# Moving weight loads between the DMA queues of SP, ScalarE and POOL in a fused mixer and ternary FFN

## The chip, the cores and the metric

The program runs on all 8 cores of one Trainium2 chip. Each core works on one of the 8 sequences and holds its own copy of the work on the weights; nothing is passed between cores. The metric is the device time in microseconds (us) of the slowest core; less is better.

## What is computed

One layer: a gated convolution mixer and a feed-forward network (FFN) with ternary weights and 8-bit activations, each behind a layer norm and with its input added. The sequence is 4096 positions of 1024 features, the inner widths are 2048 and 4096.

```python
def attn(x, W_in, conv_w, conv_b, W_out):
    h = einsum('bld,df->blf', x, W_in)
    a, g = split(h, 2, axis=-1)
    h = a * sigmoid(g)
    y = silu(causal_conv4_per_channel(h, conv_w) + conv_b)
    return einsum('blf,fd->bld', y, W_out)

def weight_quant(w):
    scale = 1.0 / clip(mean(abs(w)), 1e-05)
    return clip(round(w * scale), -1.0, 1.0) / scale

def act_quant(x):
    scale = 127.0 / clip(max(abs(x), axis=-1, keepdims=True), 1e-05)
    return clip(round(x * scale), -128.0, 127.0) / scale

def bitlinear(x, w):
    return einsum('bsi,oi->bso', act_quant(x), weight_quant(w))

x = x + attn(layernorm(x), W_in, conv_w, conv_b, W_out)
n = layernorm(x)
x = x + bitlinear(silu(bitlinear(n, w_gate)) * bitlinear(n, w_up), w_down)
```

## The kernel before

A core holds its sequence with features on the partitions and takes it in 8 tiles of 512 positions (t = 0 to 7). A tile runs a layer norm, a mixer and an FFN. Weights stream through one buffer, `arena`, that has two slots for each kind of slab, so one slab is loaded while the other is used.

*Mixer* (`tile_mixer_main`). 16 slabs of `w_in`, each with a high and a low bf16 half, give 48 matmuls per slab (L853 to L855), and then 8 slabs of `w_out` (L916 to L918). In tile 0 the halves are made from the float32 weights on the fly (`wi_split`, `wo_split`) and written to DRAM as `win_hi`, `win_lo`, `wout_hi`, `wout_lo`. Later tiles load them back: `wi_dma` issues four DMAs per `w_in` slab (two of `win_hi`, two of `win_lo`), and as the two of a pair write the same buffer, the second waits until the first has landed. Tile 1 does this on POOL's queue, tiles 2 to 7 on SP's. From tile 2 on the first two slabs are loaded during the FFN of the tile before.

*FFN* (`ffn`). A loop over 32 blocks makes gate and up (L618, L620), two blocks from one slab (a gate piece g and an up piece u). For each block VectorE scales the gate (L630), ScalarE takes its sigmoid (L633), VectorE multiplies (L635, L637) and keeps a running maximum (L646, L651). Then `amax_dance` turns the maxima into a row, which a small DMA on ScalarE's queue writes to `r_am`, and a second loop of 32 blocks multiplies by the down weights: VectorE quantises (L697, L698), and eight matmuls follow (L708), again two blocks per slab.

In tile 0 the ternary weights do not exist yet, and `wg_quant_slab` and `wd_quant_slab` make them while they are used. A piece is loaded in float32 into a staging buffer (`c2buf` for g and u, `xnl` and `xnh` in turn for the down slabs), ScalarE multiplies by the scale and rounds (L531, L551), VectorE clips to -1..1 into `arena` (L534, L555), and SP stores the result to DRAM (`wgq`, `wuq`, `wdq`) for tiles 1 to 7, which load it on POOL's queue.

What sets the order: all code is written out in one program order, and each engine's queue takes its own instructions in that order. A helper puts a semaphore wait in front of an instruction where data or a buffer asks for one, and leaves a wait out that the same queue has already passed; a wait holds all that stands behind it in that queue. All DMAs are issued from one line, L240, and all waits from L66. A DMA also waits for an earlier one on the same semaphore; SP has six semaphores in turn, POOL four, ScalarE two. In the FFN loops the call for the slab after next stands behind the odd block's matmuls, ahead of that block's work on VectorE and ScalarE.

Of the kernel before, what the change touches and what calls it, by code (L numbers as in the profile page):

```python
# [81 lines left out]
def build_program(n_tiles=8):  # L82
# [107 lines left out]
    qS = _Q("S", sS, 1, thS)  # L190
    qG = _Q("G", sG, 1, thG)
    qSY = _Q("SY", None, 1, thSY)
    dqSY = [_Q("dSY%d" % i, sdSY[i], 16, None) for i in range(6)]
    dqSC = [_Q("dSC%d" % i, sdSC[i], 16, None) for i in range(2)]
    dqG = [_Q("dG%d" % i, sdG[i], 16, None) for i in range(4)]
# [34 lines left out]
    def dma(q, dqp, dst_ap, src_ap, ins, outs):  # L230
        if dqp is dqSY:
            key = "SY"
        elif dqp is dqSC:
            key = "SC"
        else:
            key = "G"
        i = rot[key][0]
        rot[key][0] = (i + 1) % len(dqp)
        return cx.op(q, ins, outs,
                     lambda e, d=dst_ap, s=src_ap: e.dma_start(out=d, in_=s),  # L240
                     dq=dqp[i])
# [193 lines left out]
    def wi_dma(g, q=None, dq=None):  # L435
        slot = g % 2
        for (dst_off, src_dram, bslab) in (
                (WIH[slot], win_hi, b_wih[slot]),
                (WIL[slot], win_lo, b_wil[slot])):
            for (blk, coloff) in ((0, g * 128), (1, INNER + g * 128)):  # L440
                src = bass.AP(src_dram, coloff,
                              [[F, 128], [F * 128, DC], [1, 128]])
                dst = bass.AP(arena, dst_off + blk * 128,
                              [[16384, 128], [256, DC], [1, 128]])
                dma(q or qSY, dq or dqSY, dst, src, [b_dwin], [bslab])

    def wo_dma(sl, q=None, dq=None):
        slot = sl % 2
        for (dst_off, src_dram, bslab) in (
                (WOH[slot], wout_hi, b_woh[slot]),  # L450
                (WOL[slot], wout_lo, b_wol[slot])):
            src = bass.AP(src_dram, sl * 2 * 128 * D,
                          [[D, 128], [D * 128, 2], [1, D]])
            dst = bass.AP(arena, dst_off, [[16384, 128], [1024, 2], [1, D]])
            dma(q or qSY, dq or dqSY, dst, src, [b_dwout], [bslab])
# [62 lines left out]
    def wg_quant_slab(m):  # L518
        for (key, src_dram, dst_dram, off, bslab, b_stg, stg_off) in (
                ("g", wgT, wgq, WIH[m % 2], b_wih[m % 2], b_stg_g, 0),  # L520
                ("u", wuT, wuq, WIL[m % 2], b_wil[m % 2], b_stg_u, 2048)):
            srcap = bass.AP(src_dram, 2 * m * 128,
                            [[FF, 128], [FF * 128, DC], [1, 256]])
            dst_in = bass.AP(c2buf, stg_off, [[4096, 128], [256, DC], [1, 256]])
            dma(qSY, dqSY, dst_in, srcap, [], [b_stg])
            in_ap = c2buf[:, stg_off:stg_off + 2048]
            qi_ap = c2I[:, stg_off:stg_off + 2048]
            slot_ap = arena[:, off:off + 2048]
            cx.op(qS, [b_swp3[key]], [b_stg],
                  lambda e, in_ap=in_ap, qi_ap=qi_ap, key=key:  # L530
                  e.activation(qi_ap, in_ap, AF.Copy, scale=swp3[key][:]))  # L531
            cx.op(qV, [b_stg], [bslab],
                  lambda e, qi_ap=qi_ap, slot_ap=slot_ap:
                  e.tensor_scalar(slot_ap, qi_ap, -1.0, 1.0, Alu.max, Alu.min))  # L534
            dq_ap = bass.AP(dst_dram, 2 * m * 128,
                            [[FF, 128], [FF * 128, DC], [1, 256]])
            sl_ap = bass.AP(arena, off, [[16384, 128], [256, DC], [1, 256]])
            dma(qSY, dqSY, dq_ap, sl_ap, [bslab], [b_dram_q[key]])

    def wd_quant_slab(m):  # L540
        b_stg = b_stg_d[m % 2]
        stgF = xnlF if m % 2 == 0 else xnhF
        stgI = xnlI if m % 2 == 0 else xnhI
        slot = m % 2
        srcap = bass.AP(wdT, 2 * m * 128 * D, [[D, 128], [D * 128, 2], [1, D]])
        dst_in = bass.AP(stgF, 0, [[2048, 128], [1024, 2], [1, D]])
        dma(qSY, dqSY, dst_in, srcap, [], [b_stg])
        slot_ap = arena[:, WOH[slot]:WOH[slot] + 2048]
        cx.op(qS, [b_swp3["d"]], [b_stg],
              lambda e, stgF=stgF, stgI=stgI:  # L550
              e.activation(stgI[:, 0:2048], stgF[:, 0:2048], AF.Copy,  # L551
                           scale=swp3["d"][:]))
        cx.op(qV, [b_stg], [b_woh[slot]],
              lambda e, stgI=stgI, slot_ap=slot_ap:
              e.tensor_scalar(slot_ap, stgI[:, 0:2048], -1.0, 1.0,  # L555
                              Alu.max, Alu.min))
        dq_ap = bass.AP(wdq, 2 * m * 128 * D, [[D, 128], [D * 128, 2], [1, D]])
        sl_ap = bass.AP(arena, WOH[slot], [[16384, 128], [1024, 2], [1, D]])
        dma(qSY, dqSY, dq_ap, sl_ap, [b_woh[slot]], [b_dram_q["d"], b_dwd[m]])
# [266 lines left out]
        return gu, dn  # L826

    def tile_mixer_main(t, skip_slabs=False):
        if t == 0:
            wi_fn, wo_fn = wi_split, wo_split  # L830
        elif t == 1:
            wi_fn = lambda g: wi_dma(g, qG, dqG)
            wo_fn = lambda s: wo_dma(s, qG, dqG)
        else:
            wi_fn, wo_fn = wi_dma, wo_dma
        if not skip_slabs:
            wi_fn(0)
            wi_fn(1)
        for g in range(NA):
# [43 lines left out]
            for k in range(1, 4):  # L883
                cx.op(qV, [b_glu, b_consts, buf_o], [buf_c],
                      lambda e, g=g, k=k, ct=cur_t, ot=oth_t:
# [103 lines left out]
    for t in range(n_tiles):  # L989
        if t == 0:  # L990
            tile_mixer_main(0)
            quant_pass1(("g",))
            quant_rows("g")
            quant_pass1(("u",))
            quant_rows("u")
            quant_pass1(("d",))
            quant_rows("d")
            f2 = [(qV, qV.count), (qT, qT.count), (qS, qS.count)]
            for sq_ in list(dqG) + list(dqSC):
                if sq_.count:  # L1000
                    f2.append((sq_, sq_.count))
            b_p.r.extend(f2)
            tile_ffn(0)
        else:
            if t == 1:
                tile_mixer_pre(t)
            tile_mixer_main(t, skip_slabs=(t >= 2))
            tile_ffn(t, pre_next=(t < n_tiles - 1))
# [67 lines left out]
```

How the kernel before makes its waits and increments, by code:

```python
    def op(self, q, ins, outs, fn, dq=None):  # L47
# [8 lines left out]
                deps.append(b.w)  # L56
            deps.extend(b.r)
        need = {}
        for (tq, cnt) in deps:
            if need.get(tq.name, (None, 0))[1] < cnt:
                need[tq.name] = (tq, cnt)
        for (tq, cnt) in need.values():
            key = (q.name, tq.name)
            if self.known.get(key, 0) < cnt:
                sem = tq.sem
                q.thunks.append(lambda e, sem=sem, cnt=cnt: e.wait_ge(sem, cnt))
                self.known[key] = cnt
        tq = dq if dq is not None else q
        sem, step = tq.sem, tq.step
        q.thunks.append(lambda e, fn=fn, sem=sem, step=step:
                        fn(e).then_inc(sem, step))
        tq.count += tq.step
        c = (tq, tq.count)
        for b in ins:
# [7 lines left out]
def build_program(n_tiles=8):  # L82
# [919 lines left out]
            b_p.r.extend(f2)  # L1002
            tile_ffn(0)
        else:
            if t == 1:
                tile_mixer_pre(t)
            tile_mixer_main(t, skip_slabs=(t >= 2))
            tile_ffn(t, pre_next=(t < n_tiles - 1))
    for i, sq_ in enumerate(dqSY):
        if sq_.count:
            thSY.append(lambda e, s=sq_.sem, c=sq_.count: e.wait_ge(s, c))
    for i, sq_ in enumerate(dqG):
        if sq_.count:
            thG.append(lambda e, s=sq_.sem, c=sq_.count: e.wait_ge(s, c))
    for i, sq_ in enumerate(dqSC):
        if sq_.count:
            thS.append(lambda e, s=sq_.sem, c=sq_.count: e.wait_ge(s, c))
    with nc.Block() as block:
        @block.tensor
```

## Time and profile before

| what | us |
|---|---|
| median of 3 runs | 6273.15 |
| the three runs | 6123.0, 6273.15, 6372.4 |
| the profiled execution | 6132.25 |
| its span on the slowest core (core 0) | 6130.3 |
| its spans on the other cores | 6064.6 to 6114.2 |

The profile is of one execution on its slowest core. Between the span, from the first to the last instruction, and the time of that execution lie 2 us. PE is TensorE's matmuls, PEld its weight loads, DVE VectorE, ACT ScalarE, POOL GpSimd and SP the engine that only issues DMAs; a name with q (SPq, ACTq) is the queue of that engine, where its DMAs are issued. A number such as L531 is a line of the kernel above. What a row shows of a DMA on SPq or ACTq is its issue, not the transfer. Matmul ends are modelled, so starts are the safer numbers there.

### The profile page before, as it was taken

Reading aid. Unit: us, or ns where it says so; the run is one execution under the profiler, and the core shown is the slowest. Engines: PE = TensorE matmul, PEld = TensorE weight load, DVE = VectorE, ACT = ScalarE, POOL = GpSimd, SP = SyncE. Lnnn points to the kernel's source line nnn. Section 1 sums busy time; section 2 is a strip of 40 time slices with the busy share of each in tenths; the row PEclk is TensorE's granted clock in tenths of the full one; section 3 lists DMA queues with packets and bytes.
Section 4 is the critical chain, followed back from the end, with each engine's and each line's share of the span. In section 5 each row is a group of like instructions: output and inputs, shape, how many; then the busy total and the mean of one; then the engine's idle time right before and its main releaser. Section 6 shows DMA issues by size and latency. Waiting matters only on the chain.

```text
span 6130.3 us, 51228 instructions; the slowest of 8 cores (6064.6 to 6130.3 us)
## 1 busy us (share of the span) xinstructions
PE 4362.9 (71%) x16790; PEld 1652.0 (27%) x16790; DVE 2787.6 (45%) x4382; ACT 604.1 (10%) x696; POOL 364.6 (6%) x458
## 2 busy tenths in 40 slices
PE   4567663435686779776986689668966886789866
PEld 1221000111232224222332233123322332334222
DVE  3330004443532664267416752575346634764175
ACT  0112211221000101000000000010001000100010
POOL 0000000000120100011000100010001000100011
PEclk7888866677888899888997899789979997978788
DMA  3434322444122234223431333133313341334122
GB/s 90 102 109 153 137 96 79 136 143 146 50 78 69 83 102 99 75 69 97 95 98 48 96 98 102 48 93 102 103 47 97 99 108 42 105 88 97 48 76 90
DMA packets 689440, 565.46 MB, mean 92 GB/s; under 512 B 478176, under 2 KB 576544, under 8 KB 685088
## 3 DMA queue, kind: packets, MB, share of 16 engines
q1 hardware_dynamic: 553120, 285.29, 16.9%
q0 software_dynamic: 60416, 234.91, 12.8%
q10 hardware_dynamic: 75648, 41.98, 2.4%
q8 instruction: 143, 2.34, 0.2%
q14 instruction: 113, 0.93, 0.1%
HBM read 494.97 MB, written 67.11 MB: 92 GB/s over the span
## 4 chain that ended last, share of the span: by engine, by line
PE 48%; DVE 22%; DMA 14%; issue 9%; ACT 6%; DVEq 1%; ACTq 0%; SPq 0%; POOL 0%; POOLq 0%
PE pb L853 6%; PE pb L854 6%; PE pb L855 6%; PE pb L916 4%; PE pb L708 4%; PE pb L918 4%; PE pb L917 4%; PE pb L341 3%; PE pb L618 2%; PE pb L620 2%; DMA c2buf<-wuT 2%; DMA win_hi<-arena 2%; DMA c2buf<-wgT 2%; DVE dsc L635 2%; DVE sg L630 2%
## 5 line engine op out<-in xcount | busy, mean ns | idle before, releaser
L853 PE MATMUL pb<-xnh,arena 128*128 128x512 bf16 x2048 | 820.4, 401 | 294.9 <-DVE glu L872 120.7
L618 PE MATMUL pb<-xnh,arena 128*128 128x512 bf16 x1920 | 760.9, 396 | 327.7 <-DVE ybig L637 199.5
L854 PE MATMUL pb<-xnl,arena 128*128 128x512 bf16 x2048 | 819.2, 400 | 0.0
L855 PE MATMUL pb<-xnh,arena 128*128 128x512 bf16 x2048 | 815.8, 398 | 0.0
L620 PE MATMUL pb<-xnh,arena 128*128 128x512 bf16 x1920 | 758.2, 395 | 0.0
L708 PE MATMUL pb<-qring,arena 128*128 128x512 bf16 x2048 | 525.4, 403 | 160.4 <-DVE qring L698 103.8
L916 PE MATMUL pb<-ybig,arena 128*128 128x512 bf16 x1024 | 400.9, 392 | 99.6 <-DVE ybig L900 81.5
L872 DVE TENSOR_TENSOR glu<-pb,sigb 128x512 f32<-128x512 f32 x128 | 88.6, 692 | 730.5 <-ACT sigb L868 730.4
L917 PE MATMUL pb<-ybig,arena 128*128 128x512 bf16 x1024 | 400.8, 391 | 0.0
L918 PE MATMUL pb<-ybig,arena 128*128 128x512 bf16 x1024 | 400.0, 391 | 0.0
L618 PEld LDWEIGHTS pb<-xnh,arena 128*128 128x128 bf16 x1920 | 194.2, 101 | 653.1 <-issue 463.6
L853 PEld LDWEIGHTS pb<-xnh,arena 128*128 128x128 bf16 x2048 | 208.5, 102 | 592.1 <-issue 403.6
L341 PE MATMUL pb<-p_buf,ones 128*1 128x512 f32 x384 | 257.1, 759 | 137.5 <-ACT p_buf L332 111.6
L926 DVE TENSOR_TENSOR xrbuf<-pb,xbuf 128x512 f32<-128x512 f32 x64 | 44.3, 692 | 669.8 <-PE pb L918 663.6
L708 PEld LDWEIGHTS pb<-qring,arena 128*128 128x128 bf16 x2048 | 190.3, 101 | 493.9 <-issue 340.6
L886 DVE SCALAR_TENSOR_TENSOR yact<-glu,convw_s,yact 128x512 f32<-128x512 f32 x384 | 288.5, 751 | 40.5 <-DVE yact L878 0.5
L240 POOL DMA_DIRECT2D arena<-wgq x112 | 98.9, 883 | 3252.6 <-PE pb L604 1246.3
L635 DVE TENSOR_TENSOR dsc<-sg,sgs 128x512 f32<-128x512 f32 x256 | 177.3, 693 | 244.6 <-ACT sgs L633 244.6
L855 PEld LDWEIGHTS pb<-xnh,arena 128*128 128x128 bf16 x2048 | 209.3, 102 | 270.2 <-issue 73.4
L854 PEld LDWEIGHTS pb<-xnl,arena 128*128 128x128 bf16 x2048 | 208.1, 102 | 256.1 <-issue 66.0
L633 ACT ACTIVATE sgs<-sg 128x512 f32<-128x512 f32 x256 | 161.2, 630 | 1045.3 <-DVE sg L630 1045.2
L620 PEld LDWEIGHTS pb<-xnh,arena 128*128 128x128 bf16 x1920 | 193.6, 101 | 227.2 <-issue 38.3
(158 smaller groups left out, 3994.1 us busy)
## 6 DMA issues: line engine op xcount, KB each, us to landing
arena<-wgq POOLq DMA_DIRECT2D x112, 512.0 KB, 4.9
arena<-wuq POOLq DMA_DIRECT2D x112, 512.0 KB, 5.8
arena<-wdq POOLq DMA_DIRECT2D x112, 512.0 KB, 4.0
arena<-win_hi SPq DMA_DIRECT2D x192, 256.0 KB, 3.3
arena<-win_lo SPq DMA_DIRECT2D x192, 256.0 KB, 3.7
arena<-wout_hi SPq DMA_DIRECT2D x48, 512.0 KB, 4.1
arena<-wout_lo SPq DMA_DIRECT2D x48, 512.0 KB, 4.9
xbuf<-xT SPq DMA_DIRECT2D x8, 2048.0 KB, 7.8
```

Source lines behind the costliest of these rows:

```text
L341: e.matmul(pb[bank][0:1, 0:512], ones4[:, 0:1], wt[:, sl * 512:(sl + 1) * 512], start=st, stop=last))
L618: e.matmul(pb[gb][:], lg, rq, start=(c == 0), stop=(c == DC - 1))
L620: last = e.matmul(pb[ub][:], lu, rq, start=(c == 0), stop=(c == DC - 1))
L635: e.tensor_tensor(dsc[:], sg2[:], sgs[:], Alu.mult))
L708: last = e.matmul(pb[d][:], lw, qring[:, h * T:(h + 1) * T], start=(o == 0), stop=(o == NO - 1))
L853: e.matmul(pb[bank][:], lh, rh, start=(c == 0), stop=False)
L854: e.matmul(pb[bank][:], lh, rl, start=False, stop=False)
L855: last = e.matmul(pb[bank][:], ll, rh, start=False, stop=(c == DC - 1))
L886: e.scalar_tensor_tensor(ct, glu[:, k:k + T], convw[:, 4 * g + k:4 * g + k + 1], ot, Alu.mult, Alu.add))
L916: e.matmul(pb[d][:], lh, rh, start=(f_ == 0), stop=False)
L917: e.matmul(pb[d][:], lh, rl, start=False, stop=False)
L918: last = e.matmul(pb[d][:], ll, rh, start=False, stop=(f_ == NA - 1))
```

## The change

The loads of the float32 pieces in FFN tile 0 are issued from ScalarE's queue with its two DMA semaphores instead of SP's with six; the stores stay on SP. The mixer of tile 1 loads its weights on SP's queue, as tiles 2 to 7 do, instead of POOL's.

```diff
@@ wg_quant_slab
-            dma(qSY, dqSY, dst_in, srcap, [], [b_stg])
+            dma(qS, dqSC, dst_in, srcap, [], [b_stg])
@@ wd_quant_slab
-        dma(qSY, dqSY, dst_in, srcap, [], [b_stg])
+        dma(qS, dqSC, dst_in, srcap, [], [b_stg])
@@ tile_mixer_main
-        if t == 0:
-            wi_fn, wo_fn = wi_split, wo_split
-        elif t == 1:
-            wi_fn = lambda g: wi_dma(g, qG, dqG)
-            wo_fn = lambda s: wo_dma(s, qG, dqG)
-        else:
-            wi_fn, wo_fn = wi_dma, wo_dma
+        wi_fn = wi_split if t == 0 else wi_dma
+        wo_fn = wo_split if t == 0 else wo_dma
```

ScalarE's queue in the gate/up loop of FFN tile 0, one slab cycle before (the rows show what an instruction writes and reads, and the semaphores it waits for: sV VectorE, sS ScalarE, sdSY a DMA of SP, sdSC a DMA of ScalarE):

```order
L633 ACTIVATE sgs<-sg 128x512 [waits sV,sS] x2
L531 ACTIVATE c2buf<-c2buf,swp_g 128x2048 [waits sdSY2]
L531 ACTIVATE c2buf<-c2buf,swp_u 128x2048 [waits sdSY4]
L633 ACTIVATE sgs<-sg 128x512 [waits sV,sS] x2
L531 ACTIVATE c2buf<-c2buf,swp_g 128x2048 [waits sdSY0]
```

The same place now:

```order
L633 ACTIVATE sgs<-sg 128x512 [waits sV,sS] x2
L240 DMA c2buf<-wgT 128x8x256
L531 ACTIVATE c2buf<-c2buf,swp_g 128x2048 [waits sdSC1]
L240 DMA c2buf<-wuT 128x8x256
L531 ACTIVATE c2buf<-c2buf,swp_u 128x2048 [waits sdSC0]
L633 ACTIVATE sgs<-sg 128x512 [waits sV,sS] x2
```

Both loads of a slab now stand in ScalarE's queue, each directly ahead of the quantisation that waits for it and behind the two sigmoids, and they have no wait of their own left.

SP's queue in the gate/up loop, before, with its waits; loads and stores alternate:

```order
L240 DMA wgq<-arena 128x8x256 [waits sdSY1,sV,sdSY3]
L240 DMA c2buf<-wuT 128x8x256 [waits sdSY2,sS]
L240 DMA wuq<-arena 128x8x256 [waits sV,sdSY5]
L240 DMA c2buf<-wgT 128x8x256 [waits sdSY4,sS]
L240 DMA wgq<-arena 128x8x256 [waits sV,sdSY1]
```

SP's queue now, from the last g store of FFN tile 0 to the first slabs of mixer tile 1 (`outT` is the store of tile 0's output):

```order
L240 DMA wgq<-arena 128x8x256
L240 DMA wuq<-arena 128x8x256
L240 DMA wdq<-arena 128x2x1024 x16
L240 DMA outT<-c2buf 128x8x512
L240 DMA arena<-win_hi 128x8x128 x2
L240 DMA arena<-win_lo 128x8x128 x2
```

The loads are gone from between the stores, and tile 1's `w_in` slabs, which stood at the head of POOL's queue behind nothing of this FFN, now stand behind the output store on SP.

## Rows read from the trace of the kernel before

**Rows 1.** Page, part 4: shares of the chain that ended last, by engine.
```profile
PE 48%; DVE 22%; DMA 14%; issue 9%; ACT 6%; DVEq 1%; ACTq 0%; SPq 0%; POOL 0%; POOLq 0%
```
**Rows 2.** Four windows: us, busy PE, PEld, DVE, ACT, POOL, clock, DMA share, GB/s.
```profile
990.20:1347.00 356.80, 140.82 (x464) 51.03 (x464) 129.88 (x167) 82.33 (x60) 0.00 (x0) 0.67 0.48 140
1394.00:1546.00 152.00, 84.28 (x256) 27.38 (x256) 51.17 (x77) 28.02 (x14) 0.00 (x0) 0.81 0.44 148
1606.00:1822.70 216.70, 183.88 (x768) 78.61 (x768) 82.58 (x150) 19.69 (x31) 53.13 (x60) 0.90 0.29 78
2273.80:2460.60 186.80, 171.97 (x768) 75.52 (x768) 90.96 (x164) 18.41 (x30) 1.77 (x2) 0.97 0.44 107
```
**Rows 3.** Timeline, gate/up loop, FFN tile 0: start, length (us), instruction [idle before <-releaser].
```profile
1134.08 0.48 SPq L240 DMA_DIRECT2D c2buf<-wuT  x1
...
1142.03 2.00 ACT L531 ACTIVATE c2buf<-c2buf,swp_u 128x2048 int32<-128x2048 f32 x1 [10.07 <-DMA c2buf<-wuT]
...
1145.56 0.37 SPq L240 DMA_DIRECT2D wuq<-arena  x1
1146.08 0.48 SPq L240 DMA_DIRECT2D c2buf<-wgT  x1
...
1150.74 0.63 ACT L633 ACTIVATE sgs<-sg 128x512 f32<-128x512 f32 x1 [3.93 <-DVE sg L630]
...
1153.33 2.00 ACT L531 ACTIVATE c2buf<-c2buf,swp_g 128x2048 int32<-128x2048 f32 x1 [1.96 <-DMA c2buf<-wgT]
```
**Rows 4.** Tile c2buf: count, ns min/median/max, first and last start (us).
```profile
L240 SPq DMA_DIRECT2D c2buf<-wgT x16: 368/477/702, 990.2 to 1325.2; - x16
L531 ACT ACTIVATE c2buf<-c2buf,swp_g x16: 2001/2002/2006, 995.5 to 1332.1; 128x2048 int32<-128x2048 f32 x16
...
L531 ACT ACTIVATE c2buf<-c2buf,swp_u x16: 2001/2001/2002, 1006.3 to 1343.1; 128x2048 int32<-128x2048 f32 x16
```
**Rows 5.** Timeline between the gate/up loop and the down loop, FFN tile 0.
```profile
1365.53 0.63 ACT L633 ACTIVATE sgs<-sg 128x512 f32<-128x512 f32 x1 [3.93 <-DVE sg L630]
1366.06 1.99 ACT L551 ACTIVATE xnl<-xnl,swp_d 128x2048 int32<-128x2048 f32 x1
...
1369.25 1.22 DVE L555 TENSOR_SCALAR arena<-xnl 128x2048 bf16<-128x2048 int32 x1
...
1371.38 0.37 SPq L240 DMA_DIRECT2D xnh<-wdT  x1
...
1379.74 0.68 DVE L658 TENSOR_TENSOR r_t<-r_am,r_ru 1x512 f32<-1x512 f32 x1 [6.49 <-DMA r_am<-a]
...
1381.55 2.00 ACT L551 ACTIVATE xnh<-xnh,swp_d 128x2048 int32<-128x2048 f32 x1 [13.49 <-DMA xnh<-wdT]
```
**Rows 6.** Timeline of a slab cycle of the down loop, and two blocks later on.
```profile
1441.14 1.23 DVE L555 TENSOR_SCALAR arena<-xnl 128x2048 bf16<-128x2048 int32 x1 [6.26 <-ACT xnl L551]
...
1443.02 0.37 SPq L240 DMA_DIRECT2D xnh<-wdT  x1
...
1443.76 2.80 PE L708 MATMUL pb<-qring,arena 128*128 128x512 bf16 x8 [4.50 <-DVE qring L698]
...
1446.71 2.51 PE L708 MATMUL pb<-qring,arena 128*128 128x512 bf16 x8
...
1451.21 1.23 DVE L555 TENSOR_SCALAR arena<-xnh 128x2048 bf16<-128x2048 int32 x1 [6.37 <-ACT xnh L551]
...
1541.32 1.89 PE L708 MATMUL pb<-qring,arena 128*128 128x512 bf16 x8 [0.15 <-PE pb L708]
```
**Rows 7.** Timeline of POOL in mixer tile 1: a pair of w_in loads.
```profile
1619.92 0.88 POOL L240 DMA_DIRECT2D arena<-win_hi  x1 [237.82 <-PE pb L855]
1624.13 0.88 POOL L240 DMA_DIRECT2D arena<-win_hi  x1 [3.33 <-DMA arena<-win_hi]
```
**Rows 8.** Timeline of SP in mixer tile 2: pairs of w_in loads, merged.
```profile
2286.41 7.12 SPq L240 DMA_DIRECT2D arena<-win_hi  x2
...
2315.73 3.43 SPq L240 DMA_DIRECT2D arena<-win_hi  x2
```

## The prediction

> **What bounds the kernel now.** I read the chain of waits first, to learn whether transfers are on the path at all: DMA ends 14% of it [rows 1]. Then a table of four stretches [rows 2], because the change touches only FFN tile 0 and mixer tile 1. In the first two (gate/up and down loops of FFN tile 0) TensorE is busy 141 of 357 us and 84 of 152 us, and no other engine is nearer to full: nothing is at its peak, so a chain of waits must set the pace. In the third (the w_in loop of mixer tile 1) 768 matmuls take 216.7 us; in the fourth, the same loop in tile 2, the same 768 take 186.8 us.
>
> The chain of FFN tile 0 is read from one slab cycle in time order [rows 3]. SP issues the load of a u piece at 1134.08; ScalarE quantises it at 1142.03; VectorE clips it; SP issues its store at 1145.56 and only then the next g load, at 1146.08, though that load's buffer had long been free: SP is in order and the store waited for the clip. The g load ends in ScalarE's work at 1153.33, 7.25 us after its issue. The very first load, with no store ahead of it, needs 995.5 - 990.2 = 5.3 us [rows 4]. A cycle (one g and one u piece) takes (1343.1 - 1006.3) / 15 = 22.45 us [rows 4]. The down loop has the same form: load 1443.02, ScalarE some 6 us later, clip 1451.21, 10.07 us after the clip before it [rows 6].
>
> **The change, part by part.** All sums are against the profiled execution, 6132.25 us. It lies near the lowest of the runs (6123.0) and 141 us under their median, so the forecast is for an execution of that kind.
>
> *Gate/up loop of FFN tile 0.* 32 loads move from SP to ScalarE's queue; the 32 stores stay on SP. SP then holds nothing but stores, and a load waits for no store. But on ScalarE a load stands behind what comes before it in program order: two sigmoids, then g load, g quantisation, u load, u quantisation. So the g load loses its head start: before, it went out 4.05 us after the u quantisation began (1142.03 to 1146.08); now it goes out behind the second sigmoid, 8.71 us after (1150.74) [rows 3]. In return the u load goes out right behind the g quantisation instead of behind its clip and store.
>
> What the trace does not show is whether a DMA behind an ACTIVATE goes out when that ACTIVATE starts or when it ends. The nearest row speaks for the start: the quantisation at 1366.06 begins 0.10 us before the sigmoid at 1365.53 (0.63 us long) is over, so ScalarE's queue had already gone past the running sigmoid [rows 5]. I take the start, and keep the end as the other bound (a rival below). The Trainium skill (Perfetto Trace Analysis, Per-engine timelines) says that the sequencer pushes a ScalarE instruction into a wait queue and is then free to decode the next one; by that too the DMA goes out early, with the same sum, and no row here shows a DMA behind a running ACTIVATE.
>
> New cycle: 8.7 to the sigmoid, 0.1, 5.3 for the g load, which is alone (the u store went out 5 us earlier), 0.1, and 5.6 for the u load: the g store now follows it after 2.0 + 0.2 + 1.2 + 0.1 = 3.5 us, so only its last third is shared; full sharing cost 7.25 - 5.3 = 1.9, of which I take 0.3. Sum 19.8 us, 2.65 less than 22.45. Fourteen cycles: 37 us. Before them come the two slabs that are loaded ahead, with no sigmoid between: from 990.2 to the second u quantisation it is now 1006.3 + 22.4 - 990.2 = 38.5 us; then four loads nearly end to end, 5.3 + 5.4 + 5.7 + 5.7 = 22.1. That is 16 us, and the first cycle has one sigmoid instead of two, some 3 us more. Gate/up: **56 us less**. TensorE does not become the bound: its 141 us over 16 slabs are 8.8 us a slab [rows 2].
>
> *Between the loops.* Load 0 of the down weights now stands behind the last sigmoid (1365.53) instead of having landed by then. 1365.6 + 5.3 + 2.0 + 0.2 = 1373.1 for its clip, against 1369.25 [rows 5]: 3.9 us late, and the row maxima queue behind it on VectorE. Against that, the small r_am transfer, for which VectorE sits idle 6.49 us at 1379.74, ran beside the xnh load and the w_in prefetch of POOL; the prefetch is gone from there and the load comes after it. That may give back 0 to 4 us; I take 3. Net **1 us more**.
>
> *Down loop.* 16 loads move likewise; load m+1 goes out when quantisation m starts, so loads follow each other every 6 us and run ahead. What is late next is the VectorE-TensorE loop: clip to first matmul 1443.76 - 1441.14 = 2.62, sixteen matmuls to 1446.71 + 2.51 = 1449.22, that is 5.46, and 0.2 back to the next clip: 8.3 us at the clock they have now, half speed at the start of each burst. At full clock eight matmuls take 1.89 + 0.15 = 2.04 (the row at 1541.32), and the loop 6.9 [rows 6]. TensorE's gap falls from 4.5 to some 2.8 us; whether the clock then holds is open, so I take the middle, 7.55. 13 cycles x 2.52 = **33 us less** (bounds 23 and 41).
>
> *Mixer tile 1.* 64 w_in loads and 16 w_out loads move from POOL to SP. A slab is four DMAs, the second of each pair waiting for the first to land. On POOL the first two stand 4.21 us apart (1619.92 to 1624.13) [rows 7], on SP in tile 2 3.43 us [rows 8]. Tile 2 is the loop as it will be: 186.8 against 216.7 us, 29.9 less [rows 2]. In tile 2 the first pair still ran beside the store of the output, 7.12 us instead of 3.43 [rows 8]; in tile 1 that store is over by then, which I put at 4 us. **34 us less** (bounds 25 and 38). The loss: slabs 0 and 1, prefetched by POOL during the down loop, now go out behind the store of tile 0's output, after the FFN. Their cover is the layer norm, 47 us long before the first matmul; at the rates of rows 8 they need some 25.
>
> Sum: 56 - 1 + 33 + 34 = 122. 6132 - 122 = **6010 us**, 2.0% less.
>
> **The rivals.**
> *ScalarE holds the DMA until its ACTIVATE ends.* Gate cycle: 8.71 + 0.63 + 5.3 + 2.0 + 6.6 (the store now starts 1.6 us behind the u load) + 0.2 = 23.4, 1 us more; fourteen make 14, the first four loads give 7 back. Down: 5.7 + 2.0 + 0.1 = 7.8, 30 less. Mixer 34 less, join 2 more: 55 less, 6077. For it: no row of a DMA under an ACTIVATE. Against it: the overlap in rows 5.
> *Only issue time is saved.* Loads and stores share the same engines, and taking the loads off SP frees just their issue, 0.37 to 0.48 each: 32 x 0.48 + 16 x 0.37 = 21 us, and 0.5 for each of the 32 chained pairs of tile 1, 16 us: 6095. Against it: SP's wait between 1134.6 and 1145.6 is for a clip, not for an engine [rows 3]. The Trainium skill (DMA: Bandwidth & Descriptors, Issuing engines are not separate DMA queues) says that issuing from several engines only saves the sequencer's time; by that rule the result would be this one.
> *Mixer tile 1 gains nothing* (its SP chain is held by something that tile 2 does not have): 6044. Against it: rows 2.
> *Two queues at once make each load slow.* Loads then interleave with SP's stores from another queue. The one load that ran beside another queue's traffic took 1381.55 - 1371.38 = 10.2 us [rows 5]. At that price the gate cycle is 8.9 + 20.4 = 29.3, 6.9 more, fourteen make 96; the first four loads 3 more; the down cycle 10.3, 3 more; join 6 more; mixer 34 less: 6206, slower than before. It decides from about 8.7 us per load. Against it: only 3.5 us after a load does a store follow, and the store is half its size.
>
> **How the numbers follow.** Forecast 0.68, ScalarE holds 0.14, two queues 0.07, mixer nothing 0.06, issue time only 0.05. The forecast's own range is 5980 (down loop at the loads' own 6 us, mixer 38, gate 60) to 6040 (the smaller bounds, and loads 0.6 us longer). The range for 8 in 10 is 5980 to 6100: it takes in the first rival, the mixer rival and the issue rival. Faster or slower is counted by 2%, about what a measurement of this kernel can tell from no change: 2% is 123 us, 6009.6, which cuts the forecast's own range near its middle. A little over half of 0.68 gives faster 0.39; slower by over 2% asks for the two-queue case and more, 0.02; the rest, 0.59, is within 2%.
>
> **What would show each step.** Right: the u load issued within 0.2 us of the start of the g quantisation, cycles near 20 us, the first four loads done in 22 us; down clips 7 to 8 us apart with the load landed before; mixer tile 1's loop at 183 to 187 us; the clip of down slab 0 some 7.5 us after the last sigmoid. Wrong: a u load issued 2 us after the g quantisation's start (first rival), g loads of 7 us with no store beside them (two queues), first w_in matmul of tile 1 waiting for a slab. The prediction as a whole falls if the time is not under 6100.

## The result, and the profile after

| | before | after |
|---|---|---|
| median of ten executions | 6095.87 us | 6000.01 us |
| fastest and slowest of the ten | 6084.63, 6372.4 us | 5962.11, 6143.07 us |
| the profiled execution | 6132.25 us | 6003.42 us |
| mean granted clock and span of its cores | 0.850 to 0.864, 6064.6 to 6130.3 us | 0.860 to 0.872, 5942.1 to 6001.2 us |

The ratio after to before is 0.9803, with a 95% interval of 0.9775 to 0.9831: faster by about 2%, and the interval lies on both sides of 2%. Some executions of every kernel have a die at a lower granted clock and take some per cent longer (four of the ten after, at 6111 us or more; the median of the other six is 5969); ratios leave them out, medians do not, and of the kernel with the gate/up loads alone (below) the stages are read on the four undisturbed cores.

The three times shown ahead of the prediction have a median of 6273.15 us. Seven more executions of the kernel before took 6084.63 to 6098.16 us, so that median stood high by 177 us, and even the profiled execution by 36.

The slowest core after is core 7. Its chain of waits, by engine, answers to [rows 1]:

```profile
PE 49%; DVE 22%; DMA 14%; issue 9%; ACT 5%; DVEq 1%; ACTq 0%; SPq 0%; POOL 0%; POOLq 0%
```

It hardly differs, because the change touches some 830 of 6100 us. The four stretches of [rows 2] do differ (core 7; gate/up loop, steady part of the down loop, w_in loop of mixer tiles 1 and 2; columns as there):

```profile
991.00:1290.00 299.00, 136.58 (x464) 50.24 (x464) 128.82 (x167) 80.33 (x59) 0.00 (x0) 0.71 0.55 165
1340.00:1461.00 121.00, 70.93 (x263) 24.38 (x264) 62.83 (x96) 26.04 (x13) 0.00 (x0) 0.91 0.54 178
1508.00:1697.00 189.00, 172.09 (x768) 75.28 (x768) 84.44 (x156) 20.29 (x32) 3.55 (x4) 0.97 0.41 96
2145.00:2340.00 195.00, 173.10 (x768) 75.69 (x768) 95.61 (x172) 19.00 (x31) 3.51 (x4) 0.96 0.43 105
```

The same 464 matmuls of the gate/up loop now stand in 299 us instead of 357, the down loop holds a clock of 0.91 instead of 0.81, and the loop of mixer tile 1 has fallen to the time of tile 2's.

**Gate/up loop.** One cycle in time order, core 7; it answers to [rows 3]:

```profile
1041.86 0.63 ACT L633 ACTIVATE sgs<-sg 128x512 f32<-128x512 f32 x1 [3.92 <-DVE sg L630]
1041.88 0.37 ACTq L240 DMA_DIRECT2D c2buf<-wgT  x1
...
1047.23 2.00 ACT L531 ACTIVATE c2buf<-c2buf,swp_g 128x2048 int32<-128x2048 f32 x1 [4.75 <-DMA c2buf<-wgT]
1047.25 0.37 ACTq L240 DMA_DIRECT2D c2buf<-wuT  x1
...
1050.84 0.36 SPq L240 DMA_DIRECT2D wgq<-arena  x1
1052.61 2.00 ACT L531 ACTIVATE c2buf<-c2buf,swp_u 128x2048 int32<-128x2048 f32 x1 [3.38 <-DMA c2buf<-wuT]
...
1061.32 0.63 ACT L633 ACTIVATE sgs<-sg 128x512 f32<-128x512 f32 x1 [3.93 <-DVE sg L630]
1061.33 0.38 ACTq L240 DMA_DIRECT2D c2buf<-wgT  x1
```

Each load is issued 0.02 us after the start of the ACTIVATE ahead of it, not at its end (0.01 to 0.13 us for all gate/up loads of all cores but the first load of each core). Both loads take some 5.35 us (1041.88 to 1047.23, 1047.25 to 1052.61), where [rows 3] had 7.25 for a load issued behind a store. Both are still waited for in full: ScalarE sits idle for 4.75 and 3.38 us. Where the cycles lie is told by the tile, as in [rows 4]:

```profile
L531 ACT ACTIVATE c2buf<-c2buf,swp_g x16: 2001/2002/2003, 997.4 to 1285.6; 128x2048 int32<-128x2048 f32 x16
L240 ACTq DMA_DIRECT2D c2buf<-wuT x16: 374/374/385, 997.5 to 1285.6; - x16
L531 ACT ACTIVATE c2buf<-c2buf,swp_u x16: 2001/2001/2002, 1003.3 to 1291.0; 128x2048 int32<-128x2048 f32 x16
```

From the first u quantisation to the last are 287.7 us, against 336.8 in [rows 4].

**Between the loops**, which answers to [rows 5]:

```profile
1313.88 0.63 ACT L633 ACTIVATE sgs<-sg 128x512 f32<-128x512 f32 x1 [3.93 <-DVE sg L630]
1313.95 0.37 ACTq L240 DMA_DIRECT2D xnl<-wdT  x1
...
1321.07 1.23 DVE L555 TENSOR_SCALAR arena<-xnl 128x2048 bf16<-128x2048 int32 x1 [3.38 <-ACT xnl L551]
...
1325.85 0.42 ACTq L240 DMA_DIRECT2D xnh<-wdT  x1
1327.21 0.68 DVE L658 TENSOR_TENSOR r_t<-r_am,r_ru 1x512 f32<-1x512 f32 x1 [2.14 <-DMA r_am<-a]
```

The first clip now comes 7.2 us after the last sigmoid (before 3.7), and VectorE waits 2.14 us for r_am instead of 6.49.

**Down loop**, which answers to [rows 6]:

```profile
1363.15 1.23 DVE L555 TENSOR_SCALAR arena<-xnl 128x2048 bf16<-128x2048 int32 x1 [2.96 <-PE pb L708]
...
1365.38 2.00 ACT L551 ACTIVATE xnh<-xnh,swp_d 128x2048 int32<-128x2048 f32 x1 [6.58 <-DMA xnh<-wdT]
1365.51 0.38 ACTq L240 DMA_DIRECT2D xnl<-wdT  x1
...
1369.80 1.23 DVE L555 TENSOR_SCALAR arena<-xnh 128x2048 bf16<-128x2048 int32 x1 [2.96 <-PE pb L708]
...
1372.41 3.92 PE L708 MATMUL pb<-qring,arena 128*128 128x512 bf16 x16 [2.72 <-DVE qring L698]
```

Here the releaser of the clip has changed: [rows 6] had ScalarE's quantisation, now it is TensorE's matmuls (L708). The weights are there in time, and VectorE and TensorE wait for each other: 6.65 us from clip to clip, with sixteen matmuls in 3.92 us, about twice the 1.89 us that eight took in the fastest row of [rows 6].

**Mixer tile 1** on SP, from the output store to the third slab, which answers to [rows 7, 8]:

```profile
1461.10 0.38 SPq L240 DMA_DIRECT2D outT<-c2buf  x1
1461.63 8.49 SPq L240 DMA_DIRECT2D arena<-win_hi  x2
1470.17 4.33 SPq L240 DMA_DIRECT2D arena<-win_lo  x2
...
1478.91 4.17 SPq L240 DMA_DIRECT2D arena<-win_lo  x2
1522.26 3.44 SPq L240 DMA_DIRECT2D arena<-win_hi  x2
```

```profile
1508.84 0.58 PE L848 MATMUL pb<-xnh,arena 128*128 128x512 bf16 x1 [22.51 <-DVE glu L864]
```

The two prefetched slabs are issued by 1483, and the first matmul of tile 1, at 1508.84, waits for VectorE and not for them. The releaser named, L864, is a 0.16 us copy of the mixer that starts at 1508.62, right behind the last piece of the layer norm (1508.01, 0.69 us); the matmul reads what that piece writes.

### The profile page after: what moved, and what is told of

Its sections match the earlier page's. It is cut to its first block, busy times and chain, and to the rows that moved or that the text cites. A ratio compares the mean times of both kernels' runs of the same rounds, so it can differ in the third digit from the quotient of the medians.

```text
span 6001.2 us, 51161 instructions; the slowest of 8 cores (5942.1 to 6001.2 us)
## 1 busy us (share of the span) xinstructions
PE 4327.6 (72%) x16790; PEld 1644.5 (27%) x16790; DVE 2786.4 (46%) x4382; ACT 604.3 (10%) x696; POOL 295.5 (5%) x378
## 4 chain that ended last, share of the span: by engine, by line
PE 49%; DVE 22%; DMA 14%; issue 9%; ACT 5%; DVEq 1%; ACTq 0%; SPq 0%; POOL 0%; POOLq 0%
PE pb L848 6%; PE pb L850 6%; PE pb L849 6%; PE pb L708 5%; PE pb L911 4%; PE pb L913 4%; PE pb L912 4%; PE pb L341 3%; DMA arena<-win_lo 2%; PE pb L618 2%; PE pb L620 2%; DVE sg L630 2%; DVE dsc L635 2%; DMA win_hi<-arena 2%; DVE sqsc L646 2%
## 5 line engine op out<-in xcount | busy, mean ns | idle before, releaser
L708 PE MATMUL pb<-qring,arena 128*128 128x512 bf16 x2048 | 506.8, 392 | 133.0 <-DVE qring L698 73.5
L708 PEld LDWEIGHTS pb<-qring,arena 128*128 128x128 bf16 x2048 | 186.7, 99 | 451.4 <-issue 290.1
L633 ACT ACTIVATE sgs<-sg 128x512 f32<-128x512 f32 x256 | 161.2, 630 | 1043.3 <-DVE sg L630 1043.1
```

The lines of the kernel that those rows point to most:

```text
L708: last = e.matmul(pb[d][:], lw, qring[:, h * T:(h + 1) * T], start=(o == 0), stop=(o == NO - 1))
```

## The experiments

All stage times below are means over the eight cores of one profiled execution (over four where said above), start to start, in us. "Span of work" runs from the first g quantisation to the last gate sigmoid of mixer tile 1: all that the change touches. The rest, from there to the end, follows. The kernels were not all measured in one session; where their code is the same, as in the rest of all kernels but "stores on POOL, pairs apart", the times still lie between 4256 and 4281.

| kernel | first g to 2nd u quantisation | gate/up cycle, mean of 14 | last sigmoid to first clip | first to second clip | down cycle, mean of 14 | last clip to mixer 1 | w_in loop, mixer 1 | span of work | rest |
|---|---|---|---|---|---|---|---|---|---|
| before | 33.4 | 22.52 | 3.7 | 22.3 | 10.16 | 88.0 | 200.8 | 828.3 | 4269 |
| after | 18.6 | 19.66 | 7.1 | 17.9 | 6.99 | 85.8 | 168.1 | 693.3 | 4271 |
| mixer alone | 33.0 | 22.36 | 3.7 | 20.0 | 10.09 | 87.5 | 166.4 | 787.6 | 4258 |
| gate/up loads alone | 18.3 | 19.60 | 3.7 | 22.4 | 10.18 | 88.2 | 201.2 | 773.2 | 4259 |
| down loads alone | 33.0 | 22.53 | 8.0 | 19.3 | 6.94 | 85.8 | 200.9 | 782.2 | 4256 |
| loads held back | 25.3 | 23.00 | 8.0 | 17.9 | 7.41 | 86.1 | 166.7 | 752.5 | 4263 |
| stores on POOL | 16.7 | 13.69 | 3.7 | 20.6 | 6.94 | 85.1 | 167.4 | 604.9 | 4281 |
| loads on POOL | 16.7 | 13.82 | 3.7 | 21.2 | 6.97 | 85.7 | 166.6 | 607.6 | 4260 |
| stores on POOL, pairs apart | 16.9 | 13.61 | 3.7 | 20.6 | 6.96 | 85.2 | 154.2 | 591.1 | 4165 |
| before, POOL's pairs apart | 33.3 | 22.58 | 3.7 | 20.0 | 10.38 | 87.1 | 154.2 | 782.5 | 4265 |

**The mixer alone.** The kernel before, with only mixer tile 1 on SP.

```diff
-        elif t == 1:
-            wi_fn = lambda g: wi_dma(g, qG, dqG)
-            wo_fn = lambda s: wo_dma(s, qG, dqG)
```

> The kernel before with the mixer part alone: tile 1 loads its w_in and w_out slabs on SP, FFN tile 0 is as before. Parts add up (my theory): the w_in loop of mixer tile 1 falls from some 202 us, first to last gate sigmoid, to 167 to 171, and the whole is 30 to 35 us (0.5 to 0.6%) faster than before. Only issue time is saved (rival): at most 16 us. If the mixer gain hangs on a free SP after FFN tile 0 (interaction): well under 30.

Measured: ratio 0.9958 (0.9906 to 1.0011), which allows for no change too; the traces are clearer. The w_in loop takes 34.4 us less, and the first to second clip 2.3 less: POOL's prefetch no longer runs beside the r_am transfer and the xnh load (on core 0 the xnh load lands 6.8 us after its issue instead of 10.1, and VectorE goes on 4.0 us after the issue of r_am instead of 6.4). The span of work is 40.7 us shorter. So the mixer's part does not need the other two, and some of what the change gives back between the loops belongs to it.

**The gate/up loads alone.** Only the 32 loads of `wg_quant_slab` on ScalarE's queue.

```diff
-            dma(qSY, dqSY, dst_in, srcap, [], [b_stg])
+            dma(qS, dqSC, dst_in, srcap, [], [b_stg])
```

> The kernel before with the 32 gate and up loads of FFN tile 0 on ScalarE's queue, nothing else. Parts add up: slab cycle 22.5 to 19.8 us, 52 to 58 us (0.9%) faster. Only issue time is saved (rival): 15 us. Two queues make loads slow (rival): slower than before.

Measured, by the traces alone (no ratio to before was obtained): 15.1 us less to the second u quantisation and 14 x 2.92 = 40.9 less in the cycles; the span of work is 55.1 us shorter. No other stage in the table moves by more than 0.4 us.

**The down loads alone.** Only the 16 loads of `wd_quant_slab` on ScalarE's queue.

```diff
-        dma(qSY, dqSY, dst_in, srcap, [], [b_stg])
+        dma(qS, dqSC, dst_in, srcap, [], [b_stg])
```

> The kernel before with the 16 down loads of FFN tile 0 on ScalarE's queue, nothing else. Parts add up: clips of the down slabs 6.8 to 7.0 us apart instead of 10.15, which is 43 us over 13 cycles, less some 4 to 8 us between the loops (the first load now waits for the last sigmoid, and POOL's prefetch still runs beside the r_am transfer): 33 to 40 us (0.6%) faster. Only issue time is saved (rival): 6 us.

Measured: ratio 0.9878 (0.9795 to 0.9962). The cycle is 6.94 us, 3.22 less, so 45 us in fourteen; the span of work is 46.1 us shorter. The first clip comes 4.3 us later, more than in the whole change (3.4), because POOL's prefetch is still there beside the first load (on the mean of the cores 5.8 us from its issue to its quantisation, against 5.0 in the whole change). The three parts alone give 40.7 + 55.1 + 46.1 = 141.9 us, all together 135.0: they add up, but for 7 us.

**Loads held back.** The change, but each moved load also waits until the ScalarE instruction ahead of it has ended (the same edit in both functions): the first rival, made to happen.

```diff
-            dma(qS, dqSC, dst_in, srcap, [], [b_stg])
+            hold = B()
+            hold.w = (qS, qS.count)
+            dma(qS, dqSC, dst_in, srcap, [hold], [b_stg])
```

> The changed kernel, each moved load also waiting for the ScalarE instruction ahead of it to end. If the gain hangs on the load going out while that instruction still runs (my theory): the gate cycle grows from 19.8 to 23.0 (0.6 for the sigmoid, 2.0 for the quantisation, 0.6 for more overlap with the store), the first four loads by 6 to 8, the down cycle from 6.9 to 7.6: 55 to 65 us slower than the changed kernel, so only some 70 us (1.1%) faster than before. If only SP's blocked queue mattered and the moment of issue did not (rival): within 10 us of the changed kernel.

A cycle of its gate/up loop, core 0:

```profile
1185.36 0.63 ACT L637 ACTIVATE sgs<-sg 128x512 f32<-128x512 f32 x1 [3.93 <-DVE sg L634]
1186.37 0.37 ACTq L240 DMA_DIRECT2D c2buf<-wgT  x1
1191.78 2.00 ACT L533 ACTIVATE c2buf<-c2buf,swp_g 128x2048 int32<-128x2048 f32 x1 [5.78 <-DMA c2buf<-wgT]
1193.85 0.37 ACTq L240 DMA_DIRECT2D c2buf<-wuT  x1
1195.38 0.36 SPq L240 DMA_DIRECT2D wgq<-arena  x1
1199.91 2.00 ACT L533 ACTIVATE c2buf<-c2buf,swp_u 128x2048 int32<-128x2048 f32 x1 [6.13 <-DMA c2buf<-wuT]
```

The u load goes out 2.07 us after the start of the quantisation (in the changed kernel 0.02), the store now starts 1.53 us behind it, and the load takes 6.06 us instead of 5.36. The ratio to before is 0.9852 (0.9743 to 0.9960). The cycle is 23.0 us: without the early issue a gate/up cycle takes longer than before. The span of work is 59.2 us longer than in the changed kernel, and only 75.8 shorter than before. So the run-ahead of ScalarE's queue is worth nearly half of what the change brings (59 of 135 us).

**The stores on POOL.** Loads stay on SP; the stores go to POOL's queue; mixer tile 1 on SP.

```diff
-            dma(qSY, dqSY, dq_ap, sl_ap, [bslab], [b_dram_q[key]])
+            dma(qG, dqG, dq_ap, sl_ap, [bslab], [b_dram_q[key]])
...
-        dma(qSY, dqSY, dq_ap, sl_ap, [b_woh[slot]], [b_dram_q["d"], b_dwd[m]])
+        dma(qG, dqG, dq_ap, sl_ap, [b_woh[slot]], [b_dram_q["d"], b_dwd[m]])
```

> Edit: the kernel before with mixer tile 1 on SP as in the change, but in FFN tile 0 the loads stay on SP and the 48 stores go to POOL's queue, which has nothing else to do there. Theory (what was won in the gate/up loop is that no load stands behind a store's wait; ScalarE's queue gives part of it back, because the g load must wait there for the second sigmoid): loads now go out as soon as the clip ahead of them has freed their buffer, so both are landed when ScalarE comes to them, and the cycle is set by ScalarE and VectorE alone: 0.6 sigmoid + 2.0 + 2.0 + 4.1 to the next sigmoid + 4.6 to the second = 13 us at the most where the changed kernel takes 19.6; with two loads side by side perhaps 14. Fourteen cycles give 80 to 95 us more than the change; first g quantisation to last u quantisation 200 to 215 us against 292; down cycles as in the change (6.8); ratio to before near 0.965. Rival (ScalarE's queue is what helps, SP is slow for loads): the cycle stays at 19 to 22.5 us and the ratio at 0.98 to 0.995. Rival (the DMA engines are the floor): their share of 0.55 of a 19.8 us cycle is 10.9 us, so the cycle does not go under 13, and loads take 7 us or more.

Measured: ratio to before 0.9634 (0.9492 to 0.9776), cycle 13.69 us, first g to last u quantisation 16.7 + 14 x 13.69 = 208 us. One cycle, core 1:

```profile
1090.81 0.37 SPq L240 DMA_DIRECT2D c2buf<-wgT  x1
1091.27 2.00 ACT L531 ACTIVATE c2buf<-c2buf,swp_u 128x2048 int32<-128x2048 f32 x1 [3.42 <-DMA c2buf<-wuT]
1091.34 0.89 POOL L240 DMA_DIRECT2D wgq<-arena  x1 [8.78 <-DVE arena L534]
1094.75 0.37 SPq L240 DMA_DIRECT2D c2buf<-wuT  x1
...
1100.52 1.99 ACT L531 ACTIVATE c2buf<-c2buf,swp_g 128x2048 int32<-128x2048 f32 x1
1104.84 2.00 ACT L531 ACTIVATE c2buf<-c2buf,swp_u 128x2048 int32<-128x2048 f32 x1 [2.33 <-DMA c2buf<-wuT]
1105.01 0.37 SPq L240 DMA_DIRECT2D c2buf<-wgT  x1
```

and its gate/up window (columns of [rows 2]):

```profile
1023.76:1217.30 193.54, 124.60 (x436) 47.82 (x436) 123.76 (x162) 73.13 (x56) 24.46 (x27) 0.80 0.78 232
```

The g quantisation at 1100.52 no longer waits for its load; the u quantisation still does, 2 to 3 us a cycle, because its load takes 10.1 us (1094.75 to 1104.84) with the g load and two stores beside it. That load, the quantisation (2.0), the clip (1.2) and some 0.4 between them are the cycle. The size was forecast well and the reason only half: I had the loads landed in time and ScalarE and VectorE as the limit, and it is the transfers sharing the DMA engines, as the last of the three had it. Two stretches show the sharing, the middle of the lone g load of the changed kernel (core 7) and of the u load above (core 1; columns of [rows 2], the DMA share is the last but one):

```profile
1043.00:1046.50 3.50, 3.50 (x17) 1.50 (x16) 2.35 (x4) 0.00 (x0) 0.00 (x0) 0.92 0.95 291
1096.00:1104.00 8.00, 6.11 (x19) 2.34 (x20) 6.34 (x10) 2.58 (x3) 0.45 (x1) 0.62 0.89 262
```

One load alone already keeps the DMA engines at a share of 0.95, and two loads with two stores have hardly more to share among them. That this is what makes the load long is read from these shares; no run was made for it alone.

**The loads on POOL.** As the change, but the 48 loads on POOL's queue instead of ScalarE's.

```diff
-            dma(qSY, dqSY, dst_in, srcap, [], [b_stg])
+            dma(qG, dqG, dst_in, srcap, [], [b_stg])
...
-        dma(qSY, dqSY, dst_in, srcap, [], [b_stg])
+        dma(qG, dqG, dst_in, srcap, [], [b_stg])
```

> Edit: as the change, but the 48 loads of FFN tile 0 go to POOL's queue instead of ScalarE's; stores stay on SP, mixer tile 1 on SP. Theory (the split of loads and stores counts, and a queue without other work in it): as with the stores on POOL, cycle 12 to 14 us, first g to last u quantisation 200 to 215 us, down cycle 6.8, ratio to before near 0.965; if a load on POOL costs 0.5 to 1 us more than on SP, it stays hidden. Rival (DMAs issued by POOL are slow, as the pairs of mixer tile 1 on POOL were): loads of 6.5 us or more, cycle over 15 us.

Measured: ratio 0.9637 (0.9488 to 0.9787), cycle 13.82 us. The median load takes 9.3 us (g) and 9.4 us (u) from issue to landing, so the rival's "6.5 us or more" came true, but not its cycle of over 15, and the loads on SP beside stores on POOL were as long (7.3 and 10.6 us). Which of SP and POOL has the loads does not matter; that loads and stores stand in different queues, with nothing else in front of the loads, does. With the queue the number of DMA semaphores changes too, six on SP, four on POOL, two on ScalarE: six and four gave the same cycle for the loads; two without the computing instructions of ScalarE in front was not tested.

**POOL's pairs apart.** The kernel before, mixer tile 1 still on POOL, but there the second load of a pair no longer waits for the first. In `wi_dma` the second half is tracked by a buffer of its own, for which the matmuls wait too.

```diff
+            b2.r = b2.r + bslab.r + ([bslab.w] if bslab.w else [])
...
-                dma(q or qSY, dq or dqSY, dst, src, [b_dwin], [bslab])
+                dma(q or qSY, dq or dqSY, dst, src, [b_dwin],
+                    [b2 if q and blk else bslab])
...
-            cx.op(qT, [b_wih[slot], b_wil[slot], b_xnh, b_xnl],
+            cx.op(qT, [b_wih[slot], b_wil[slot], b_hi2[slot], b_lo2[slot],
+                       b_xnh, b_xnl],
```

> Edit: the kernel before, mixer tile 1 still on POOL's queue, but its pairs of w_in loads are no longer chained (two buffers as above, tile 1 alone). Theory (POOL cost tile 1 its time only through the chain: 4.2 us from one load of a pair to the next against 3.4 on SP, twice a slab): the loop falls from 201 us (first to last gate sigmoid) to 156 to 168, as low as on SP or lower, 33 to 45 us off the whole. Rival (transfers issued by POOL move slowly, or its issue is the limit): the loop stays above 185 us.

Measured: ratio to before 0.9887 (0.9795 to 0.9978), span of work 45.8 us shorter. Two of its slabs on POOL, core 0, and the window of its w_in loop in tile 1:

```profile
1634.20 1.75 POOL L240 DMA_DIRECT2D arena<-win_hi  x2 [6.85 <-PE pb L859]
1635.94 1.76 POOL L240 DMA_DIRECT2D arena<-win_lo  x2
1644.56 1.76 POOL L240 DMA_DIRECT2D arena<-win_hi  x2 [6.86 <-PE pb L859]
```

```profile
1614.30:1768.50 154.20, 154.04 (x714) 69.65 (x712) 84.27 (x150) 18.41 (x31) 51.08 (x60) 1.00 0.45 110
```

The loop takes 154.2 us on POOL, against 200.8 chained on POOL and 166 to 168 chained on SP. POOL now waits for TensorE to free a slab and issues four loads within 3.5 us; TensorE is busy for the whole window at a granted clock of 1.00. So POOL was not a slow place to issue from; the chain of two loads in each half of a slab was what cost the time, and on SP a link of it is shorter (by how much stands under *Mixer* below).

**Stores on POOL and all pairs apart.** The kernel with the stores on POOL, and the edit above for every tile (`b2 if True and blk else bslab`).

> Edit: the kernel with the stores on POOL and, besides, the two loads of a pair in the w_in slabs are tracked as two buffers, so the second no longer waits for the first to land; the matmuls wait for all four. Theory (the pace of the w_in loop of tiles 1 to 7 is the chained pairs: 3.5 + 0.4 + 3.7 + 3.7 us is 11.3 a slab, TensorE needs 10.4): the four loads go out within 2 us, and a slab takes 10.4 to 10.8; first to last gate sigmoid of mixer tile 1 is 156 to 162 us instead of 167 to 171, and the same in tiles 2 to 7, 10 to 15 us each, 60 to 100 us less than with the stores on POOL alone. Rival (TensorE sets the pace and the clock falls when it gets no pause): less than 30 us less, with a lower granted clock in the loop. Rival for the change's own mixer term: if the loop does not gain, the chained pairs did not set it.

Measured: ratio to before 0.9408 (0.9284 to 0.9531), best of these kernels, spans 5740.9 to 5758.2 us. The w_in loops of tiles 2 to 7 on core 0 take 156.4 to 161.2 us where the changed kernel needs 174.5 to 180.7, and the rest after mixer tile 1 falls from some 4270 to 4165 us. Against the stores on POOL alone, the loops of tiles 2 to 7 take 16 to 20 us less each on the mean of the cores and that of tile 1 13 less, 117 us in all: more than the 60 to 100 that were expected. One of them:

```profile
2051.40:2208.10 156.70, 155.46 (x720) 70.17 (x718) 82.09 (x150) 18.41 (x30) 1.76 (x2) 1.00 0.59 125
```

The clock did not fall when TensorE got no pause: it is 1.00 here and was 0.97 in tile 2 of [rows 2].

## Why the prediction was right and wrong

The forecast of 6010 us and its range held the time (6000.01 us), and the sum of 122 us stands beside 135.0 measured in the traces. The step that failed is the base of the forecast: "It lies near the lowest of the runs (6123.0) and 141 us under their median, so the forecast is for an execution of that kind." Against the median shown, 6273.15, a time of 6010 says 263 us less, or 4.2%; what came is 96 us between the medians of ten and a ratio of 0.9803. I had three times that differ by 249 us and took the place of the profile among them as enough, without saying what difference I forecast for a typical pair; the sum itself, 122 of 6132, was a ratio of 0.980. The profiled execution was itself 36 us above the median of ten. From that median the same sum leads to 5974, inside the 5962 to 6003 of the six executions after that took less than 6010. That the measured median came near 6010 is luck: the base was 36 too high and the sum 13 too low, which together leads to 5961, and the median of the ten after stands 31 above that of those six. Four of the six lie under 5980, the lower end of the range.

Term by term, as the prediction put it and as the traces have it:

| term | predicted | measured |
|---|---|---|
| loads ahead of the gate/up loop | 16 less | 14.9 less (33.4 to 18.6) |
| gate/up cycles, with the first | 37 + 3 less | 40.0 less (14 x 2.86) |
| between the loops | 1 more | 1 less (26.0 to 25.0, last sigmoid to second clip) |
| down cycles | 33 less (bounds 23 and 41) | 44 less (14 x 3.17) |
| last clip to mixer tile 1 | none | 2 less |
| w_in loop of mixer tile 1 | 34 less (bounds 25 and 38) | 33 less (200.8 to 168.1) |
| sum | 122 less | 135 less |

*Gate/up: right, by its own steps.* "I take the start": loads go out 0.02 us behind an ACTIVATE's start. The cycle of 19.8 came out at 19.8 on core 7 (1041.88 to 1061.33 is 19.45, the mean of the last thirteen 19.83; 19.66 on the mean of the cores, the first cycle with it), made as described: a head start lost for g, an early u load. The Trainium skill (Perfetto Trace Analysis, Per-engine timelines) says that ScalarE's sequencer passes an instruction on and goes on to decode the next; these 0.02 us agree with it. The held-back kernel shows what the other choice would have been: 23.0 measured, 23.4 worked out. Only the four loads ahead of the loop were short-priced, "5.3 + 5.4 + 5.7 + 5.7 = 22.1": on core 7 they end at 24.9 (991.89 to 1016.83), the last two at 6.8 and 6.4 us. Before, the same stretch took 37.8 on core 0 (990.2 to 1028.0), not the 38.5 that the prediction worked out from a mean cycle.

*Between the loops: right but for 2 us.* 3.4 us late at the first clip where 3.9 were named, and 4.4 back at the second where I took 3 of "0 to 4".

*Down loop: mis-sized.* The mechanism came as described, but of the size I wrote: "whether the clock then holds is open, so I take the middle, 7.55." It held: the granted clock of the stretch is 0.91 where it was 0.81, sixteen matmuls take 3.92 us with 2.72 between the bursts, and the cycle is 6.99 on the mean (6.65 in the rows shown; the first two on core 7 take 9.31 and 8.24), near the 6.9 that the prediction gave for full clock. And I counted 13 cycles where the loop has 14. The middle of the two ends was a guess for which no row spoke; the term is 44 us and not 33.

*Mixer: right in size*, which was taken from the loops of tiles 1 and 2. But the reason went no further than that SP's pairs are closer, and its two figures are not alike: 4.21 us is from the start of one issue to the start of the next, the 3.43 of [rows 8] from the start of the first issue to the end of the second. The second starts 3.07 us after the first (2315.73):

```profile
2318.80 0.36 SPq L240 DMA_DIRECT2D arena<-win_hi  x1
```

From start to start, a pair of win_hi takes 4.51 us on POOL before and 3.14 on SP after, a pair of win_lo 4.77 and 4.03 (medians over the loop of tile 1, all cores). With the pairs apart POOL is faster than SP chained, so what was won are these shorter links of a chain, two a slab, and not a better queue.

*The rivals.* ScalarE holding the DMA was wrong for the change, and its price was too low: 55 less forecast, 76 measured when it is made so (the gate/up cycles cost 7 us where 14 were priced, the down cycles gave 38 where 30 were). Only issue time: ruled out, since the two stages of the moved loads gave 99 us (14.9 + 40.0 + 44) and their issue was priced at 21. The Trainium skill (DMA: Bandwidth & Descriptors, Issuing engines are not separate DMA queues) has it that all issuers share the same DMA engines and that only issue time is gained; the first half agrees with the 10.1 us load beside others, the second does not agree with this kernel, where a load gained its place ahead of a store's wait. Two queues making loads slow: not here, at 5.35 us; in the kernels with POOL it is real, 10.1 us, and there it is outweighed by the loads going out earlier. Mixer gains nothing: ruled out.

*Later stages.* The rest, from mixer tile 1 to the end, is 4269 before and 4271 after on the mean of the cores: nothing was given back. The mean span fell by 132.6 us, the slowest core's by 129.1, and by the ratio the time fell by 0.0197 x 6095.87 = 120. Cores 6 and 7 of the profiled execution took 4307 us for the rest where cores 0 to 5 took 4245 to 4273, at a clock of 0.860 and 0.861 against 0.861 to 0.872 (core 5, with 4245, has 0.861 too); that such cores set the time may be the difference, but no run was made for it.

## What to carry to other kernels

Loads and stores that alternate in one in-order queue cost more than their transfers when each store waits for compute: look in the timeline for a load that goes out right behind a store although its buffer is long free, and move one of the two to a queue that has nothing else to wait for. The queue of an engine that computes does only part of the job, as its computing instructions stand ahead of the load in program order: here the cycle went from 22.5 to 19.7 us, and to 13.7 with a queue that had nothing else in front of the loads. Before a queue is blamed for slow loads, see whether two loads are chained only because they share one tracked buffer. And a forecast needs its base as well as its sum: where the times of a kernel spread by 4%, say which of them the difference is taken from.

## What the runs showed that was not expected

A load of 1 MB takes 5.35 us alone and 10.1 us beside another load and two stores, where the share of the DMA engines is 0.89 (0.95 in the middle of the load alone). Even so the cycle fell from 19.7 to 13.7 us: a load twice as long but issued earlier was the better bargain.

Four loads of 256 KB sent out within 3.5 us, without a chain, take the w_in loop to 154.2 us, 10.3 a slab, where the chain on SP held it at about 11.2 (168.1 / 15). TensorE was within 8% of its limit in a loop that looked bound by it (172 of 187 us in [rows 2]), and that 8%, in seven tiles, was worth 117 us against the stores on POOL alone, not much less than the whole change.
